# A weight product over 32 row tiles, computed over pairs of tiles with seven products of halves

## The diff under test

The first index of the two-by-two blocks below is the tile of a pair, the second a half of the 1024-long contraction (for x), and for the weight a half of the contraction and a half of the 1072 columns (536). Four sums of blocks of x (S1 to S4) are made by DVE for each pair, four sums of blocks of the weight (T1 to T4) once at the start. The seven products P1 to P7 go alternately to two groups of two PSUM banks each, a product as 2 column parts of 268 x 4 chunks x 3 matmuls. DVE combines the products in SBUF (`u`) into the four blocks of z (`make_c11` ... `make_c21`), from which ACT and DVE make hi and lo. The first pair is computed plainly, with eight block products of the same shapes. In SBUF the space of the raw weight blocks is reused for the lo parts, and the transposed x of a pair has one buffer. The mixing matrices are kept dense and placed into a block-diagonal tile by DMA. The column sums of the weight are made by ACT, which reads the weight a second time, by rows, with an accumulating copy; these sums are transposed on PE and brought to the second operand through DRAM as before.

```diff
+HK = KC // 2
+HC = COLS // 2
+PART = HC // 2
...
+B11, B21, T2, T3, T1, B22, T4 = range(7)
+NOPS = 7
+OPS = ("P1", "P2", "P6", "P7", "P5", "P3", "P4")
+LEFT = {"P1": "A11", "P2": "A12", "P6": "S2", "P7": "S3", "P5": "S1", "P3": "S4", "P4": "A22"}
+RIGHT = {"P1": B11, "P2": B21, "P6": T2, "P7": T3, "P5": T1, "P3": B22, "P4": T4}
+PLACE = {"A11": 0, "S1": 0, "A12": 1, "S4": 1, "S2": 2, "S3": 3, "A22": 4}
+NPLACE = 5
+PRODS = NPART * len(OPS)
+SUMS = ("S1", "S3", "S2", "S4")
...
+        wa_hi = sb("wa_hi", [P, NOPS, HK, HC], F32R)
+        w_place = slab("w_slab", NOPS * HK * HC * 4)
+        wa_lo = at("wa_lo", [P, NOPS, HK, HC], w_place, F32R)
+        w_raw = at("w_raw", [P, NOPS, HK, HC], w_place)
+        RAW = {(0, 0): T1, (1, 0): T4, (0, 1): T3, (1, 1): T2}
+        HI = {(0, 0): B11, (1, 0): B21, (0, 1): T4, (1, 1): B22}
...
+            def load_wn(n):
+                place = n % WN_PLACES
+                if n >= WN_PLACES:
+                    sp.wait_ge(wn_summed, n - WN_PLACES + 1)
+                if n == 0:
+                    sp.dma_start(wn_sb[0:LR, 0, :], a_rows).then_inc(wn_in[0], 16)
+                else:
+                    sp.dma_start(wn_sb[:, place, :], w_rows[n - 1]).then_inc(wn_in[place], 16)
...
+            def store(q, i):
+                sp.wait_ge(half_added, half_by(q, i, 1))
+                sp.dma_start(out[q * 2 + i], xo[:, i, :]).then_inc(stored[i], 16)
+            def reload_blk(q):
+                sp.wait_ge(t_mixed, q * 2)
+                sp.wait_ge(blk_lo_ready, q * 2)
+                for i in range(2):
+                    load_blk(q * 2 + i, i)
+            def load_raw(q):
+                sp.wait_ge(xs_lo_ready["S4"], q - 1)
+                sp.wait_ge(xs_lo_ready["A22"], q - 1)
+                sp.dma_start(raw[:], x_t[q]).then_inc(raw_in, 16)
+            def refill(q, i):
+                sp.wait_ge(half_done, half_by(q - 1, i, 1))
+                fill_up(q * 2 + i, i)
+            def reload_x(q, i):
+                sp.wait_ge(stored[i], q * 16)
+                load_x(q * 2 + i, i)
+            def body(q):
+                reload_blk(q)
+                if is_pair(q, 1):
+                    load_raw(q + 1)
+                refill(q, 0)
+                store(q - 1, 0)
+                if not is_pair(q, 1) and not is_pair(q, LAST):
+                    load_raw(q + 1)
+                reload_x(q, 0)
+                refill(q, 1)
+                store(q - 1, 1)
+                reload_x(q, 1)
...
+            def t_op_high(k, made):
+                act.wait_ge(w_sum_ready, made)
+                act.activation(wa_hi[:, k, :, :], w_raw[:, k, :, :], ACT.Copy).then_inc(t_op_hi[k], 1)
+            def left_high(q, name, free):
+                if name in SUMS:
+                    act.wait_ge(s_made, sum_by(q, name))
+                else:
+                    act.wait_ge(raw_in, q * 16)
+                if free is not None:
+                    act.wait_ge(prods, prod_by(*free))
+                act.activation(xs[:, PLACE[name], 0, :], left_raw(name), ACT.Copy).then_inc(xs_hi_ready[name], 1)
+            def z_high(name, source):
+                act.activation(quad(z_hi, name), source, ACT.Copy).then_inc(z_hi_ready[name], 1)
...
+            def sum_wn(n):
+                place = n % WN_PLACES
+                act.wait_ge(wn_in[place], 16 * (n // WN_PLACES + 1))
+                if n == 0:
+                    act.activation(wn_sb[0:LR, 0, :], wn_sb[0:LR, 0, :], ACT.Copy, accum_out=a_sum[:, 0:1]).then_inc(wn_summed, 1)
+                else:
+                    act.activation(wn_sb[:, place, :], wn_sb[:, place, :], ACT.Copy, accum_out=ws_col[:, 0, n - 1:n]).then_inc(wn_summed, 1)
...
+            def w_sum(dst, a, b, before):
+                if before:
+                    dve.wait_ge(w_sum_ready, before)
+                dve.tensor_tensor(w_raw[:, dst, :, :], w_raw[:, a, :, :], w_raw[:, b, :, :], ALU.subtract).then_inc(w_sum_ready, 1)
+            def t_op_low(k):
+                dve.wait_ge(t_op_hi[k], 1)
+                dve.tensor_tensor(wa_lo[:, k, :, :], w_raw[:, k, :, :], wa_hi[:, k, :, :].bitcast(F32), ALU.subtract).then_inc(t_op_lo[k], 1)
+            def left_sum(q, name):
+                if name == "S1":
+                    dve.wait_ge(raw_in, q * 16)
+                    dve.tensor_tensor(s1_raw[:], x_half(1, 0), x_half(1, 1), ALU.add).then_inc(s_made, 1)
+                elif name == "S3":
+                    dve.wait_ge(s_made, sum_by(q, "S1"))
+                    dve.tensor_tensor(x_half(1, 0), x_half(0, 0), x_half(1, 0), ALU.subtract).then_inc(s_made, 1)
+                elif name == "S2":
+                    dve.wait_ge(s_made, sum_by(q, "S3"))
+                    dve.wait_ge(xs_lo_ready["A11"], q)
+                    dve.tensor_tensor(x_half(0, 0), s1_raw[:], x_half(0, 0), ALU.subtract).then_inc(s_made, 1)
+                else:
+                    dve.wait_ge(s_made, sum_by(q, "S2"))
+                    dve.wait_ge(xs_lo_ready["A12"], q)
+                    dve.tensor_tensor(x_half(0, 1), x_half(0, 1), x_half(0, 0), ALU.subtract).then_inc(s_made, 1)
+            def left_low(q, name):
+                place = PLACE[name]
+                dve.wait_ge(xs_hi_ready[name], q)
+                dve.tensor_tensor(xs[:, place, 1, :], left_raw(name), xs[:, place, 0, :].bitcast(F32),
+                                  ALU.subtract).then_inc(xs_lo_ready[name], 1)
+            def make_c11(q):
+                dve.wait_ge(prods, prod_by(q, "P2"))
+                dve.wait_ge(p1_copied, q)
+                if not is_pair(q, 1):
+                    dve.wait_ge(z_lo_ready["22"], q)
+                dve.tensor_tensor(u[:, 1, :, :], acc_x, u[:, 0, :, :], ALU.add).then_inc(c11_made, 1)
+            def make_u2(q):
+                dve.wait_ge(prods, prod_by(q, "P6"))
+                dve.wait_ge(c11_made, q)
+                dve.tensor_tensor(u[:, 0, :, :], acc_a, u[:, 0, :, :], ALU.add).then_inc(u2_made, 1)
+            def make_u3(q):
+                dve.wait_ge(prods, prod_by(q, "P7"))
+                dve.wait_ge(u2_made, q)
+                if not is_pair(q, 1):
+                    dve.wait_ge(z_lo_ready["21"], q)
+                dve.tensor_tensor(u[:, 2, :, :], acc_x, u[:, 0, :, :], ALU.add).then_inc(u3_made, 1)
+            def make_u4_c22(q):
+                dve.wait_ge(prods, prod_by(q, "P5"))
+                dve.wait_ge(u3_made, q)
+                dve.tensor_tensor(u[:, 0, :, :], acc_a, u[:, 0, :, :], ALU.add).then_inc(u4_made, 1)
+                dve.wait_ge(z_lo_ready["11"], q + 1)
+                dve.tensor_tensor(u[:, 1, :, :], acc_a, u[:, 2, :, :], ALU.add).then_inc(c22_made, 1)
+            def make_c12(q):
+                dve.wait_ge(prods, prod_by(q, "P3"))
+                dve.wait_ge(u4_made, q)
+                dve.tensor_tensor(u[:, 0, :, :], acc_x, u[:, 0, :, :], ALU.add).then_inc(c12_made, 1)
+            def make_c21(q, part):
+                dve.wait_ge(prods, prod_by(q, "P4", part))
+                dve.tensor_tensor(u[:, 2, part, :], acc_a[:, part, :], u[:, 2, part, :], ALU.add).then_inc(c21_made, 1)
+            def z_low(q, name, source):
+                dve.wait_ge(z_hi_ready[name], q + 1)
+                dve.tensor_tensor(quad(z_lo, name), source, quad(z_hi, name).bitcast(F32), ALU.subtract).then_inc(z_lo_ready[name], 1)
...
+            def sum_cases():
+                dve.wait_ge(abc_summed, 1)
+                dve.wait_ge(b_cols_in, 16)
+                dve.tensor_tensor(b_cols[:], b_cols[:], abc_ps.unsqueeze(1).to_broadcast([P, WN, LR]), ALU.mult).then_inc(b_scaled, 1)
+                dve.wait_ge(b_scaled, 1)
+                dve.reduce_sum(b_red[:], b_cols[:].rearrange("p n (a r) -> p n a r", a=NLORA), AX_X).then_inc(b_red_ready, 1)
+                dve.wait_ge(b_red_ready, 1)
+                dve.wait_ge(wn_summed, WN + 1)
+                dve.tensor_tensor(ws_col[:, 1:NCASE, :], b_red[:].rearrange("p n a -> p a n"),
...
+            def body(q):
+                more = not is_pair(q, LAST)
...
+                else:
+                    add_x(q - 1, 0, 0)
+                    z_low(q - 1, "21", u[:, 2, :, :])
+                    left_low(q, "A22")
+                    left_low(q, "S1")
+                    add_x(q - 1, 0, 1)
+                    blk_low(q, 0)
+                    make_c11(q)
+                    left_low(q, "S4")
+                    add_x(q - 1, 1, 0)
+                    z_low(q, "11", u[:, 1, :, :])
+                    make_u2(q)
+                    add_x(q - 1, 1, 1)
+                    blk_low(q, 1)
+                    make_u3(q)
+                    if more:
+                        left_sum(q + 1, "S1")
+                        left_sum(q + 1, "S3")
+                        left_low(q + 1, "S3")
+                    make_u4_c22(q)
+                    p_22(q)
+                    if more:
+                        left_low(q + 1, "A11")
```

(218 more changed lines are left out.)

975 lines of the change are left out of this document (462 added, 513 removed).

## The computation

```python
att = softmax(h @ W2 + b2)                               # 64 x 8
agg_w = einsum('bk,koi->boi', att, weight[..., 0])       # 64 x 64 x 64
agg_b = att @ bias_k
c = einsum('boi,bih->boh', agg_w, x) + agg_b[:, :, None]
y = einsum('bsd,od->bso', c, ffn_weight) + ffn_bias
lo = einsum('bsr,bor->bso', einsum('bsd,brd->bsr', c, A[b]), B[b])   # rank 16, three adapters
out = x + y + where(batch has an adapter, lo, 0)
```

## Baseline

| | |
|---|---|
| time, median of 3 runs | 486.13 us (486.07 to 486.58) |
| the profiled execution: its time, its span | 485.81 us, 484.0 us |
| PE busy | 467.6 us (97%), 2711 matmuls |
| DVE busy | 194.9 us (40%), 395 instructions |
| ACT busy | 106.5 us (22%), 225 instructions |
| DMA | 70.04 MB, queue busy 45.8% of 16 engines' span |
| chain that ended last | PE 93%, of it the main product (L792) 78%; DVE 4% |
| mean granted TensorE clock | 0.979 of full speed |

### Profiler output for the unedited kernel

One profiled execution on the slowest core, in us unless ns is written; L12 is line 12 of the kernel. 1 busy time (PEld: TensorE's weight loads), 2 busy tenths in 40 slices (PEclk: granted clock), 3 DMA queues, 4 the chain that ended last, 5 costly groups with the idle time before them and its releaser, 6 DMA issues.

```text
span 484.0 us, 8390 instructions
## 1 busy us (share of the span) xinstructions
PE 467.6 (97%) x2711; PEld 448.5 (93%) x2711; DVE 194.9 (40%) x395; ACT 106.5 (22%) x225; POOL 26.3 (5%) x26
## 2 busy tenths in 40 slices
PE   7969699999999999999999999999999999999996
PEld 6756699999999999999999999999999999999996
DVE  7996135333334343333443433334434333344332
ACT  6742012211112122121121221211212212112110
POOL 4951000000000000000000000000000000000000
PEclk9779989999999999999999999999999999999999
DMA  8844166653444335444443355354434544444222
GB/s 227 268 144 76 42 188 186 202 165 122 159 153 149 115 127 165 153 137 155 154 141 124 126 165 165 122 158 154 141 120 131 165 157 130 157 154 142 85 78 88
DMA packets 27033, 70.04 MB, mean 145 GB/s; under 512 B 7507, under 2 KB 10963, under 8 KB 27024
## 3 DMA queue, kind: packets, MB, share of 16 engines
q1 hardware_dynamic: 27024, 69.92, 45.8%
HBM read 52.14 MB, written 17.74 MB: 144 GB/s over the span
## 4 chain that ended last, share of the span: by engine, by line
PE 93%; DVE 4%; issue 1%; DMA 1%; SPq 0%; ACT 0%; DVEq 0%
PE z_ps L792 78%; PE out_ps L817 9%; PE out_ps L838 3%; DVE wa_lo L582 2%; PE t_ps L811 2%; DMA wa_stage<-in_wa 1%; DVE row_masks L634 0%; DVE starts_f L627 0%; PE out_ps L859 0%; DVE xt_lo L570 0%; PE spare_ps L904 0%; DVE under L630 0%; PE out_ps L904 0%; PE out_ps L905 0%; PE spare_ps L905 0%
## 5 line engine op out<-in xcount | busy, mean ns | idle before, releaser
L792 PE MATMUL z_ps<-wa_hi,xt_hi 128*128 128x358 f32 (+1 forms) x768 | 256.9, 335 | 7.3 <-DVE wa_lo L582 6.8
L792 PE MATMUL z_ps<-wa_hi,xt_lo 128*128 128x358 f32 (+1 forms) x768 | 252.5, 329 | 0.0
L792 PE MATMUL z_ps<-wa_lo,xt_hi 128*128 128x358 f32 (+1 forms) x768 | 252.2, 328 | 0.0
L792 PEld LDWEIGHTS z_ps<-wa_hi,xt_hi 128*128 128x128 f32 x768 | 146.6, 191 | 10.6 <-issue 7.1
L792 PEld LDWEIGHTS z_ps<-wa_lo,xt_hi 128*128 128x128 f32 x768 | 147.2, 192 | 1.3
L792 PEld LDWEIGHTS z_ps<-wa_hi,xt_lo 128*128 128x128 f32 x768 | 146.4, 191 | 0.0
L608 DVE TENSOR_TENSOR z_lo<-z_ps,z_hi 128x358 fp32r<-128x358 f32 (+1 forms) x96 | 49.0, 510 | 191.4 <-ACT z_hi L475 191.4
L475 ACT ACTIVATE z_hi<-z_ps 128x358 fp32r<-128x358 f32 (+1 forms) x96 | 43.7, 455 | 335.5 <-PE z_ps L792 335.5
L570 DVE TENSOR_TENSOR xt_lo<-xt_stage,xt_hi 128x1024 fp32r<-128x1024 f32 x30 | 36.8, 1225 | 18.0 <-ACT xt_hi L457 18.0
L663 DVE TENSOR_TENSOR out_tile<-out_ps,x_tile 128x512 f32<-128x512 f32 x64 | 41.0, 684 | 0.8 <-PE out_ps L859 0.8
L457 ACT ACTIVATE xt_hi<-xt_stage 128x1024 fp32r<-128x1024 f32 x31 | 32.6, 1050 | 7.0 <-DMA xt_stage<-in_x_t 7.0
(11 more groups left out here) (103 smaller groups left out, 172.1 us busy)
## 6 DMA issues: line engine op xcount, KB each, us to landing
x_tile<-in_x SPq DMA_DIRECT2D x32, 512.0 KB, 4.7
xt_stage<-in_x_t SPq DMA_DIRECT2D x31, 512.0 KB, 3.3
out<-out_tile SPq DMA_DIRECT2D x31, 512.0 KB, 2.9
b_sel<-up_scratch SPq DMA_DIRECT2D x192, 64.0 KB
wa_stage<-in_wa SPq DMA_DIRECT2D x8, 358.0 KB, 5.5
wa_stage<-in_wa SPq DMA_DIRECT2D x4, 356.0 KB, 5.8
b_sel<-ws_scratch SPq DMA_DIRECT2D x64, 12.0 KB
xt_stage<-in_x_t SPq DMA_DIRECT2D x2, 256.0 KB, 4.1
```

The costliest lines, as they stand in the source:

```text
L792: mm = pe.matmul(z_ps[h][:, 0:hi - lo], x_part[:, s, c, :], w_part[:, c, lo:hi], start=(c == 0 and i == 0), stop=(c == KC - 1 and i == 2))
```

## Measured

Run time went up by 6.9%.

The changed kernel takes 518.42 us (median of 4 runs, 517.15 to 524.35) against 486.1 us of the kernel before: 1.069 times as long, 95% interval 1.065 to 1.073. The profiled execution took 517.15 us, its span is 515.4 us.

The account below looks back on a forecast made before the run. PE was taken to bound the kernel once the start is over: 486 us, minus 34 saved on PE, plus 6 of stalls, plus 8 at the start, gives 466 us, between 451 and 486; faster 0.83, same 0.03, slower 0.14.

Parts of the forecast that it names:

- The saving on PE: Main matmuls of a pair: 168 shorter ones replace 144, 2.4 us less, about 25.0 us a pair; 34 us less in all.
- The 0.11 us of matmuls of 204 columns: Distance between matmul starts on PE that short ones do not seem to beat; 268 columns were estimated just above, at 0.127 us.
- The stall of a pair: Steady pairs: products wait for DVE's sums, in a fixed order; 0.4 us allowed per pair, 6 us in all.
- DVE's busy share: DVE in the steady pairs: some 35 added calls, about 20 us per pair, take it from 35% busy to some 75%.
- The way to a slower time that the prediction named: DVE's ordered chain, with the single x buffer late, sets the pair's length: 28.5 us, about 510 us in all; slower 0.14.
- The start: Before the steady pairs: weight sums and splits on DVE, second weight reading, adapter sums' way through DRAM; 8 us more.

## Review

### Why the prediction was wrong

**The forecast was 466 us, faster; measured were 518.42 us against 486.1, slower by 6.9%.** The change does save PE the time that was forecast, but as written it does not let PE use it. The main cause is SP's order: in each pair the load of the next pair's transposed x stands behind the nine small loads that fill a tile's second operand (mostly rows of the adapters' B and of the weight's sums) and behind a store. In the pair around 300 us the buffer was free at 295.9 us, the load was issued at 298.53 and landed 7.5 us later, when DVE had waited 3.03 us for it (1.1 to 2.3 us in the other pairs of the loop). With this load issued ahead of the fill, and nothing else changed, the kernel took 491.67 us, 26.8 us less, where the change had made it 32.3 us slower.

**The saving on PE: right.** The prediction took 0.165 us for a matmul of 358 columns and 0.127 us for one of 268, and from that 25.0 us for a pair of tiles against 27.4 us before. Measured were 0.123 us for a matmul (24 of them from 302.12 to 305.08 us) and 25.03 us for the one pair that waits for nothing; with the load moved and DVE's steps reordered twelve pairs of the loop took 25.18 us each. The 0.11 us of matmuls of 204 columns, which might have bounded the gain, was not reached at 268.

**The stall of a pair: this is the step that failed.** It was put at 0.4 us a pair, 6 us in all. Measured were 28.03 us a pair, 3.0 us above 25.03, and with the third pair (32.8 us) 43.8 us in all, which is more than the 36.9 us saved (387.3 - 350.4). The allowance was taken from DVE's busy share, about 75%, which leaves time over. The way to that share does not add up, as it counts 20 us of DVE calls a pair on top of the 35% of before, more than a pair has room for; but 20 us is what DVE does in a pair altogether (78% of 25.18 us in the kernel with the load moved and DVE's steps reordered), so the share came out right. It was the wrong thing to ask. DVE takes its steps in a fixed order, and one that waits holds up all behind it: DVE's first sum of the next pair stands ahead of the sums of the fifth and sixth product, on which PE's next steps wait. The question to ask was when the one x buffer comes free, and what SP is doing at that time.

**The way to a slower time that the prediction named was what happened.** It said that DVE's ordered chain, with the single x buffer arriving late, might set the pair's length, at 28.5 us a pair and about 510 us; measured were 28.03 us and 518.42 us. The mechanism was seen and given too little weight, a chance of 0.14. That the time came near is in part luck: by that way the pairs would have added 15 us and the start 8 us, and measured were 6.9 and 22.5 us. The experiments split the mechanism: the load's place accounts for 26.8 us, and with the load moved, DVE's own order, two steps for the next pair placed ahead of the sixth product's sum, for 12.9 us more (491.67 to 478.74 us).

**The start: too small.** It was put at 8 us longer; the product of the first four tiles ended 22.5 us later (113.2 us against 90.7). The prediction counted the weight sums, the second reading of the weight and the adapter sums' way through DRAM, all at 8 us, and left out what shares an order or a place. ACT could not write the first part of z before eight writes of the adapters' B to DRAM had landed, as both lie in the same place of SBUF; it waited 10.9 us for the last of them:

```profile
33.70 0.62 ACT L571 ACTIVATE z_hi<-group_a 128x536 fp32r<-128x536 f32 x1 [10.94 <-DMA bias_scratch<-up_lo]
```

With B in another place the product of the first four tiles ended 7.2 us sooner, of which the third pair gave 2.0 us back. Without the second reading of the weight and its sums by ACT it ended 6.5 us sooner, of which the third pair gave 4.2 us back. In the kernel with the load moved in the loop, taking the third pair's load and the second pair's fifth and sixth product ahead of the first fills of the second operand let it end 9.3 us sooner, of which 2.5 us went back. B's place and this order together, which would add up to 16.5 us, brought the end to 97.7 us, 15.5 us sooner, and still 7.0 us later than in the kernel before.

**A wait can cost PE more than its own length.** In the windows of the kernel after, behind a wait of 2.41 us that ended at 254.38 us, and around the wait of 3.14 us (busy us of PE, PEld, DVE, ACT, POOL; clock; DMA):

```profile
254.30:258.00 3.70, 2.81 (x21) 2.62 (x22) 3.35 (x9) 1.47 (x5) 0.00 (x0) 1.00 0.41 142
...
299.00:307.90 8.90, 8.90 (x73) 8.86 (x72) 3.16 (x6) 0.61 (x2) 0.00 (x0) 1.00 0.84 267
307.90:311.30 3.40, 0.30 (x3) 0.08 (x1) 2.82 (x7) 1.91 (x4) 0.00 (x0) 1.00 0.42 166
311.30:315.00 3.70, 3.67 (x18) 3.70 (x19) 3.29 (x8) 1.03 (x3) 0.00 (x0) 0.54 0.44 142
315.00:324.00 9.00, 9.00 (x68) 8.65 (x67) 6.90 (x13) 3.31 (x7) 0.00 (x0) 1.00 0.09 20
```

After the wait of 3.14 us the granted clock was 0.54 for 3.7 us, near the lower of its two levels (1.2 GHz; the upper is 2.4), and a matmul came every 0.23 us (311.98 to 312.21) and not every 0.123. That pair took 29.8 us (286.51 to 316.33), 4.8 us more than 25.03, with a wait of PE of 3.14 us. The Trainium skill ("TensorE: Matmul & The Clock Gate", section "Part 1: The HAM clock gate (the "warmup" mystery)") names these two levels, the lower one after PE has been idle. The trace agrees for this wait, 0.54 after it and 1.00 on both sides. Not every wait does this: behind that of 2.41 us the clock stayed at 1.00, and in the thirteen pairs with waits it fell in three.

**The change itself was sound.** With the load issued first, DVE's steps reordered, the start reordered and B in a place of its own, and with the same arithmetic, the kernel took 463.74 us, 0.955 of the kernel before (0.953 to 0.957). So the work that the forecast of 466 us counts fits into that time, but in another order than that of the kernel it was made for; what the change as written lost, 518.42 - 463.74 = 54.7 us, was order and shared space.

What stays open: why the start still is 7.0 us longer with all of these. PE there waits 6.1 us for the first fill and 6.8 us for DVE's first addition of x; no run took these away. The second reading of the weight is in that kernel too, and no run leaves it out there.

### What to carry to other kernels

When work moves from PE to an engine that runs its steps in order, the busy share of that engine says little: write down for each step of a period when its input arrives, and follow the input back to the queue that issues its load. A load into a single buffer belongs directly behind the wait that frees the buffer, and whatever else the issuing queue does at that time has to stand behind it (here 26.8 us). If a change cuts the bound engine's work by the forecast amount and the time still rises, compare a period that prepares no successor (here the last pair) with the others: it shows what a period costs without the waits.

### What the runs showed of the hardware beyond what was expected

SP's issuing takes time that counts. A fill of nine loads with its two reads of an index kept SP from 291.7 to 297.7 us, 6.0 us, as long as a 1 MB load of x takes to land (5.9 us in the median). The load of x stood behind this fill in the queue. The Trainium skill ("DMA: Bandwidth & Descriptors", section "Issuing engines are not separate DMA queues") says that issuing on several engines only saves the sequencer's time for it, "which is usually small relative to the DMA itself". For the one large load the trace agrees: 0.37 us of issuing and 7.5 us to landing. But the issuing of nine small loads adds up, and a large load behind them waits for all of it: here it was issued 2.6 us after its buffer was free, and issuing it ahead of them was worth 26.8 us.
